# Output projection behind the q, k, v projection on TensorE, accumulation behind the maxima on VectorE, in a pipelined attention layer

### What does this kernel compute?

```python
x = x + attn(layernorm(x))          # W_Q, W_K, W_V, W_O, biases
x = x + ffn(layernorm(x))           # gate, up, down of width 704, integer weights
# attn, for each head:
q, k = rotary(x @ W_Q + b_Q), rotary(x @ W_K + b_K);  v = x @ W_V + b_V
scores = where(causal, q @ k.T / sqrt(128), 0)
max_v = max(abs(scores)); sgn = sign(scores)
w = sgn * exp(sgn * scores - max_v)
attn = w / (sum(abs(w)) + 1e-6)
out += (attn @ v) @ W_O
```

### What does the change do?

In an even slot TensorE issues the output projection after the q, k, v projection of the slot instead of before it. In an odd slot VectorE issues the accumulation after the maxima of the next tile instead of before them.

```diff
@@ tensor, slot
                     scores(s + 2, it)
-                if s % 2 == 0 and s >= 4 and not (last and s - 4 >= SLOTS):
-                    project_out((s - 4) // 2, it)
                 if s % 2 and s >= 3 and not (last and s - 3 >= SLOTS):
                     weigh_values((s - 3) // 2, it)
...
                     project_qk(it * ITER_PJ + n, head // 2 % 2, head % 2, c)
+                if s % 2 == 0 and s >= 4 and not (last and s - 4 >= SLOTS):
+                    project_out((s - 4) // 2, it)
@@ vector, slot
-                if s % 2 and s >= 5 and not (last and s - 5 >= SLOTS):
-                    accumulate((s - 5) // 2, it)
                 projected_out = s % 2 == 0 and s >= 4 and not (last and s - 4 >= SLOTS)
                 if projected_out:
                     denominators((s - 4) // 2, it)
                 if not (last and s + 1 >= SLOTS):
                     maxima(s + 1, it)
+                if s % 2 and s >= 5 and not (last and s - 5 >= SLOTS):
+                    accumulate((s - 5) // 2, it)
```

### Where does the old version spend its time?

The page is one execution under the profiler, slowest core; times in us unless marked ns, Lnnn a source line. Parts: engine busy times, 40 slices in busy tenths (PEclk is TensorE's granted clock), DMA queues, the critical chain, the costliest instruction groups (busy, mean ns, idle before and its releaser), DMA issues.

```text
span 2449.1 us, 50175 instructions
## 1 busy us (share of the span) xinstructions
PE 2207.5 (90%) x14352; PEld 1964.4 (80%) x14352; DVE 2097.0 (86%) x5192; ACT 1723.4 (70%) x3651; POOL 1670.1 (68%) x1592
## 2 busy tenths in 40 slices
PE   5999999988799999998979999999798999999978
PEld 4888888877688888887768888888686888888867
DVE  7999999985799999998479999999857999999984
ACT  3777777783477777877347777777735777777763
POOL 3777877771487777876257777777526777777742
PEclk9999999999899999999989999999998999999999
DMA  4222122221212222222021222222202221122221
GB/s 122 55 51 54 48 55 55 54 62 44 58 51 55 55 51 51 51 55 78 27 65 51 51 52 55 54 52 55 70 26 69 55 55 50 51 51 55 55 66 35
DMA packets 83770, 134.77 MB, mean 55 GB/s; under 512 B 11936, under 2 KB 29984, under 8 KB 83488
## 3 DMA queue, kind: packets, MB, share of 16 engines
q1 hardware_dynamic: 83488, 131.29, 20.4%
HBM read 59.94 MB, written 4.19 MB: 26 GB/s over the span
## 4 chain that ended last, share of the span: by engine, by line
PE 45%; issue 23%; DVE 18%; POOL 7%; ACT 5%; DVEq 1%; DMA 1%; ACTq 0%; POOLq 0%; SPq 0%
PE zp L382 17%; PE mb L382 13%; PE sc L382 9%; PE tp L441 6%; DVE e_sb L804 5%; POOL v_sb L1083 3%; DVE wt L722 2%; DVE part L769 2%; DVE den L815 2%; POOL e_sb L1040 2%; DVE acc L830 2%; DVE wo L722 2%; ACT e_sb L605 1%; POOL qk L1033 1%; DVE raw L767 1%
## 5 line engine op out<-in xcount | busy, mean ns | idle before, releaser
L1040 POOL TENSOR_TENSOR e_sb<-e_sb,sg 128x128 f32<-128x128 f32 (+7 forms) x512 | 705.2, 1377 | 221.7 <-ACT e_sb L605 219.0
L382 PE MATMUL sc<-qk 128*128 128x512 f32 (+2 forms) x2304 | 555.7, 368 | 22.9 <-DVE neg_max L810 18.6
L382 PE MATMUL zp<-wt,v_sb 128*128 128x256 f32 x3840 | 514.9, 287 | 19.0 <-DVE acc L830 16.7
L382 PEld LDWEIGHTS zp<-wt,v_sb 128*128 128x128 f32 x3840 | 495.0, 195 | 38.4 <-issue 25.2
L605 ACT ACTIVATE e_sb<-e_sb,neg_max 128x128 f32<-128x128 f32 (+7 forms) x512 | 396.8, 775 | 105.6 <-DVE neg_max L810 105.3
L722 DVE TENSOR_TENSOR wt<-tp,wt 128x512 fp32r<-128x512 f32 (+3 forms) x768 | 400.2, 548 | 61.5 <-ACT wt L582 56.3
L382 PEld LDWEIGHTS sc<-qk 128*128 128x128 f32 x2304 | 377.2, 190 | 76.2 <-DVE neg_max L810 20.6
L804 DVE CUSTOM_DVE_ANT_0 e_sb<-sc,sg 128x128 f32<-128x128 f32 (+7 forms) x512 | 383.4, 749 | 41.1 <-POOL sg L1021 36.4
L582 ACT ACTIVATE wt<-tp 128x512 fp32r<-128x512 f32 (+3 forms) x768 | 347.1, 487 | 93.5 <-PE tp L441 88.0
L599 ACT ACTIVATE sg<-sc 128x128 bf16<-128x128 f32 (+7 forms) x512 | 333.8, 652 | 97.8 <-PE sc L382 97.0
L382 PE MATMUL mb<-xt,wqkv 128*128 128x512 f32 x1440 | 383.0, 402 | 14.2 <-DVE part L769 14.1
(11 more groups left out here) (75 smaller groups left out, 2944.4 us busy)
## 6 DMA issues: line engine op xcount, KB each, us to landing
swp<-raw SPq DMA_DIRECT2D x512, 128.0 KB, 2.3
w_stage<-w_attn SPq DMA_DIRECT2D x136, 256.0 KB, 3.2
e_sb<-x SPq DMA_DIRECT2D x5, 1024.0 KB, 5.6
bias_sb<-biases SPq DMA_DIRECT2D x34, 130.0 KB, 2.8
acc<-x SPq DMA_DIRECT2D x4, 1024.0 KB, 5.6
out<-acc SPq DMA_DIRECT2D x8, 512.0 KB, 3.4
swp<-w_gu SPq DMA_DIRECT2D x8, 352.0 KB, 3.4
raw<-w_gu SPq DMA_DIRECT2D x8, 352.0 KB, 5.3
```

The source lines that it names most:

```text
L382: last = nc.tensor.matmul(dst, stat[a], mov[c], start=start and n == 0, stop=stop and n == 2, skip_group_check=not check)
L1040: nc.gpsimd.tensor_tensor(e, e, sg_tile(tile), ALU.mult).then_inc(w_ready, 1)
```

### How long did it take before?

| what | value |
|---|---|
| time, median of 3 runs | 2448.86 us (2444.77 to 2451.69) |
| profiled execution, its own time | 2451.07 us |
| span of the profile | 2449.1 us, mean granted clock 0.977 |
| TensorE (PE) busy | 2207.5 us, 90% |
| VectorE (DVE) busy | 2097.0 us, 86% |
| ScalarE (ACT) busy | 1723.4 us, 70% |
| GpSimd (POOL) busy | 1670.1 us, 68% |

### What happened to the run time?

New time over old: 1.0784, so slower.

| | before | changed |
|---|---|---|
| time, median (range, runs) | 2448.05 us (2444.77 to 2451.69, 4) | 2640.19 us (2636.60 to 2643.46, 4) |
| span of the profile, mean granted clock | 2449.1 us, 0.977 | 2639.7 us, 0.948 |
| PE busy | 2207.5 us, 90% | 2296.5 us, 87% |
| DVE busy | 2097.0 us, 86% | 2124.7 us, 80% |
| ACT busy | 1723.4 us, 70% | 1721.5 us, 65% |

The changed kernel is slower by 7.8%: ratio 1.0784, 95% interval 1.0762 to 1.0806, or 192 us.

The account below looks back on a forecast made before the run. TensorE, busy 90% of the span, was not taken to set the pace alone, but to bound the stretch from the sixth slot to the next fourth. 2449 + 51 + 10 - 10 gave near 2500 us; predicted 2497, range 2440 to 2530.

Parts of the forecast that it names:

- The step that failed: Slot 6: the v projection still starts at 900.23, once VectorE frees the mb bank behind the low half of zt.
- what VectorE gives back: VectorE: accumulation filled time in which the next tile's sign mask came ready; estimated 0 to 0.4 us a head, 0 to 25 us.
- the wait in slot 4 vanishes: TensorE, fourth slot: output projection's 0.59 us wait for zt's low half goes; at most 38 us, a third or less kept.
- 64 times 0.8, 51 us: TensorE, sixth slot: it idles until the v projection, then pays 0.7 to 0.9 us for the output projection, in 64 heads.
- The wait for the sign mask: VectorE's maxima: they already lose 36.4 us to the next tile's mask, and the accumulation had filled time before it.
- the accumulation of slot 7 idles about 1 us: VectorE: accumulation, started at 901.15 before, would wait for a projection ending near 902.6; about 1 us idle, mostly hidden.
- The rival way to a faster kernel: VectorE moves with TensorE's earlier scores and transposes, keeping 0.6 us per fourth slot; near 2425 us; chance of faster 0.17.
- The upper bound, 2530 us: Whole kernel: top of the predicted range 2440 to 2530 us, around 2497 us; chance of slower 0.70.
- the three terms: Sum over the kernel: 51 us sixth-slot order, plus 10 us VectorE gives back, minus 10 us kept in the fourth slot.

### Why was the prediction wrong: right direction, a quarter of the size?

The main cause of the measured outcome, 2448.05 to 2640.19 us: in slot 6 of a head TensorE must wait for the bank of the v projection (mb, which VectorE has to read first), and the output projection, which used to run in that wait, now runs behind it. In every second head, the long ones, VectorE also frees that bank later than before (the v projection starts 22.7 us after the start of its head, before 21.3), so that TensorE idles 3.84 us at once, after which the granted clock fell to 0.50. The v projections' wait rose from 20 to 134 us in all. With the output projection of slot 6 alone put back in front, the kernel took 2548.97 us, 91 us less.

Both moves are in it. With VectorE's move first they measured +128 us (VectorE's move alone, 2577.60), -29 us (TensorE's in slots 0, 2 and 4 added, 2548.97) and +91 us (TensorE's in slot 6 added). With TensorE's first, they measured +211 us (alone, 2660.36) and -20 us (VectorE's added). The costs overlap and are no fixed shares.

The prediction was 2497 us, 48 us more than before; the change cost 192. The step that failed is that VectorE's schedule was left where it was. The prediction let the v projection of slot 6 start at the same moment as before, and priced what VectorE gives back at 0 to 25 us. Either move alone makes VectorE late in every second head, by idle time in slots 3 and 5: 0.83 and 0.78 us for the sign mask with VectorE's move alone, 1.52 and 0.74 us for the output projection with TensorE's alone. Its addition of epsilon, 1.26 us long before, is then held behind GpSimd for 1.84 and 1.85 us. The v projection starts 23.7 and 23.4 us after the start of its head, where it was 21.3.

Point by point:

- It said that the wait in slot 4 vanishes and that a third or less of it is kept, about 10 us. The wait vanished. What TensorE's move in slots 0, 2 and 4 brought, with VectorE's in place, was 29 us, larger than the term but of its sign. Part of that is a wait that VectorE's move had itself made longer: 1.34 us in slot 4 of every second head in the run with that move alone, against 0.59 to 0.66 before.
- It said that in slot 6 the v projection waits for the bank that VectorE frees behind zt (the values' product that the output projection reads), and that the output projection is paid for afterwards: 64 times 0.8, 51 us. The order it described is what happened; the size was not. At full clock the projection takes 0.7 us behind the v projection, as predicted, and the heads without a slow v projection lose 1.8 us in all, 1.3 of which came back with slot 6 put back. In the long heads the wait had become one long one, and the projections behind it ran at half the clock: from 968.08 to 971.78 us v and output projection took 3.70 us, against 2.25 in the head before. Twelve unused matmuls in that wait gave back 37 us. The prediction had no term for the clock, though the mean granted clock of the kernel before, 0.977, showed that it can fall here.
- It said that VectorE gives back 0 to 0.4 us a head, 0 to 25 us, about 10. VectorE's move alone cost 128 us, 2.0 us a head; on top of TensorE's it gained 20. The wait for the sign mask was named and is there, 0.78 us in every second head, and the maxima's mask wait rose from 36 to 85 us in all. But the prediction stopped at the wait itself. Behind it VectorE's next operations met GpSimd's at another moment: the addition of epsilon on 128x2 lasted 1.85 us instead of 1.26 (0.16 us where nothing holds it), ending with GpSimd's operation, 965.23 beside 965.21 us. Over the kernel its busy time rose from 94 to 156 us. Written on 128x1 twice, in both kernels, it lasted 0.20 us, and the change's cost fell from 192 to 134 us.
- It said that the accumulation of slot 7 idles about 1 us, mostly hidden. It was 2.76 us in a long head, since the projection it waits for came after the slow v projection. Whether it is hidden was not tried by itself.
- The rival way to a faster kernel, in which VectorE moves forward with TensorE's earlier scores, did not come: the maxima ran into their mask instead.
- The upper bound, 2530 us, took the three terms as independent and small. They feed each other: a wait of VectorE, then a stretched addition, then a longer wait of TensorE, behind which the clock fell.

The Trainium skill has the hold on VectorE: "SBUF — State Buffer", section "Who interferes with whom", says that a VectorE operation in a mode with two ports is shut out for the whole length of a GpSimd instruction that started first, and "VectorE: DVE Perf Modes", section "What auto-detection actually checks", that such a mode is taken when a single source and the destination are in SBUF and the outermost dimension of each, leaving out those of size one, is even in both or equal. The traces agree on the hold: in the kernel before and in the changed one, all 84 and 118 additions on 128x2 that lasted over 0.18 us end within 0.03 us of the end of a GpSimd operation. That the 128x2 form used two ports is what this suggests; no row shows the mode itself, nor why the 128x1 form, 0.20 us for two, is not held.

What stays open: how the 134 us that remain with the split addition divide between the mask wait, the order in slot 6, the clock and the small waits of the odd slots (0.31 us for the accumulation before the 24-matmul product in each head). No run took the mask wait away alone.

### What carries over to other kernels?

An operation that seems out of place in a tight queue may be filling a wait: before moving it, ask for each slot what the engine does in the gap it leaves, and whether the operation now in front is ready. On two engines that hold each other up, a shift of 0.8 us can cost more than 0.8 us, so list which short operations in the queue already last longer than their usual time. Here 1.59 us of added matmuls inside a wait of 3.84 us of TensorE made the kernel 37 us faster, so one long wait can cost more than its length. And when two moves are made together, measure each alone: here their costs, 211 and 128 us, do not add up to the 191 of both.

### What did the runs show of the hardware?

- A 128x2 float32 addition of a constant on VectorE lasted from 0.149 to 1.855 us in the changed kernel, the long ones ending with the GpSimd operation that ran; in the two kernels the reciprocal on 128x2 never lasted over 0.159 us and the negation on 128x1 never over 0.155. Splitting the addition made the kernel before faster by 1.9% (2452.66 to 2404.16 us), with 256 instructions more.
- The subtraction with both inputs in SBUF (the weights' low half, 128x512) took 0.80 us in the kernel before, 0.92 in the changed one, and 1.62 with VectorE's move alone, where it ran into a GpSimd operation that ended at 944.60 us, 0.55 us before it did.
- The v projection took 2.93 us instead of 1.70 behind a wait of 3.84 us, and 1.70 behind 2.43 us that followed 1.59 us of matmuls; in 6 of 28 such heads it still took over 2 us. A wait of 2.49 us, then an output projection, then 0.35 us was also followed by a slow one (2.74 us).
